# Graph layers: attention-layer weight loads moved from ScalarE's queue to the sync queue, and work reordered at two seams

**Profile.** The page is one execution under the profiler, slowest core; times in us unless marked ns, Lnnn a source line. Parts: engine busy times, 40 slices in busy tenths (PEclk is TensorE's granted clock), DMA queues, the critical chain, the costliest instruction groups (busy, mean ns, idle before and its releaser), DMA issues.

```text
span 516.1 us, 7813 instructions
## 1 busy us (share of the span) xinstructions
PE 496.6 (96%) x2983; PEld 427.2 (83%) x2983; DVE 374.9 (73%) x644; ACT 226.6 (44%) x382; POOL 74.6 (14%) x72
## 2 busy tenths in 40 slices
PE   3999999999999999998999999999999999999996
PEld 2889989988989988997778888888888888878875
DVE  4845886599889999997765556566698878777633
ACT  5765443415966666667732222223233232223211
POOL 1272313100000000000000000000083333322400
PEclk9999999999999999999999999999999999999998
DMA  9872273403013234238911111100022232222211
GB/s 257 225 240 81 79 212 121 136 2 113 2 48 111 83 104 137 81 122 297 302 45 40 41 41 40 41 0 0 1 79 81 81 90 69 81 79 81 76 46 44
DMA packets 22186, 49.15 MB, mean 95 GB/s; under 512 B 4798, under 2 KB 10709, under 8 KB 22018
## 3 DMA queue, kind: packets, MB, share of 16 engines
q1 hardware_dynamic: 20879, 44.66, 29.2%
q10 hardware_dynamic: 1008, 3.67, 2.1%
q0 software_dynamic: 256, 0.26, 0.2%
HBM read 33.05 MB, written 16.85 MB: 97 GB/s over the span
## 4 chain that ended last, share of the span: by engine, by line
PE 85%; DVE 7%; DMA 4%; ACT 2%; issue 1%; SPq 0%; ACTq 0%; DVEq 0%
PE ps L1324 11%; PE ps L1588 9%; PE ps L1589 9%; PE ps L1590 9%; PE ps L1483 8%; PE ps L1569 7%; PE ps L1570 7%; PE ps L1571 7%; PE ps L1393 4%; DMA x_scratch<-xt 2%; PE ps L1412 2%; PE ps L1541 1%; PE ps L1555 1%; DMA xt<-xh_scratch 1%; PE ps L1543 1%; PE ps L1542 1%
## 5 line engine op out<-in xcount | busy, mean ns | idle before, releaser
L1588 PE MATMUL ps<-h_hi,att_hi 125*125 125x512 f32 (+1 forms) x190 | 73.5, 387 | 0.0
L1589 PE MATMUL ps<-h_lo,att_hi 125*125 125x512 f32 (+1 forms) x190 | 72.6, 382 | 0.0
L1590 PE MATMUL ps<-h_hi,att_lo 125*125 125x512 f32 (+1 forms) x190 | 72.5, 382 | 0.0
L1569 PE MATMUL ps<-wg,gT_hi 128*125 128x512 f32 x160 | 63.9, 399 | 0.7 <-DVE wg L1093 0.7
L1570 PE MATMUL ps<-wg,gT_hi 128*125 128x512 f32 x160 | 63.1, 394 | 0.0
L1571 PE MATMUL ps<-wg,gT_lo 128*125 128x512 f32 x160 | 63.0, 394 | 0.0
L1483 PE MATMUL ps<-msg_hi,adj_hi 125*125 125x288 f32 x180 | 50.3, 303 | 0.2 <-ACT adj_hi L594 0.2
L1483 PE MATMUL ps<-msg_lo,adj_hi 125*125 125x286 f32 x180 | 45.9, 295 | 0.0
L469 POOL TENSOR_TENSOR some<-first_att 125x625 f32<-125x625 f32 x1 | 2.4, 2442 | 279.3 <-DVE first_att L1153 279.3
L687 ACT ACTIVATE em<-ps,rinv 125x512 f32<-125x512 f32 (+1 forms) x21 | 14.0, 668 | 64.2 <-DVE hp L1197 64.2
L1590 PEld LDWEIGHTS ps<-h_hi,att_lo 125*125 125x125 f32 x190 | 35.2, 186 | 7.9
(11 more groups left out here) (215 smaller groups left out, 1111.7 us busy)
## 6 DMA issues: line engine op xcount, KB each, us to landing
xt<-in_x SPq DMA_DIRECT2D x10, 448.0 KB
xh_scratch<-xt SPq DMA_DIRECT2D x10, 448.0 KB
xt<-xh_scratch SPq DMA_DIRECT2D x10, 448.0 KB
x_scratch<-xt SPq DMA_DIRECT2D x10, 448.0 KB
x1t<-x_scratch SPq DMA_DIRECT2D x10, 448.0 KB
xr<-x_scratch SPq DMA_DIRECT2D x10, 448.0 KB
out_x<-xr SPq DMA_DIRECT2D x19, 224.0 KB
wg_raw<-in_L_gnn_W ACTq DMA_DIRECT2D x7, 512.0 KB, 8.3
```

The costliest lines, as they stand in the source:

```text
L1569: M.matmul(to, hi, wg[k][:, 0, cut], start=n == 0, stop=False)
L1588: M.matmul(to, hi[:, s, :], h_hi[:, s, cut], start=s == 0, stop=False)
L1589: M.matmul(to, hi[:, s, :], h_lo[:, s, cut], start=False, stop=False)
L1590: return M.matmul(to, lo[:, s, :], h_hi[:, s, cut], start=False, stop=s == TILES - 1)
```

**Old kernel.**

| | before |
|---|---|
| time, median of 3 | 517.11 us (516.56 to 517.95) |
| profiled execution | 517.95 us, span 516.1 us, granted clock 0.997 |
| TensorE busy | 496.6 us (96%) |
| VectorE busy | 374.9 us (73%) |
| ScalarE busy | 226.6 us (44%) |
| DMA, 226 to 236 us | share 0.53, 159 GB/s |
| DMA, 236 to 248 us | share 0.97, 345 GB/s; TensorE busy 10.22 of 12.00 us |
| DMA, 248 to 262 us | share 0.72, 224 GB/s; TensorE busy 13.27 of 14.00 us |
| weight piece 0, sync queue, from issue to landing | 5.0 us |
| weight pieces 1 to 7, ScalarE's queue, median from issue to landing | 8.3 us |
| 262 to 380 us | TensorE busy 118.00 of 118.00 us |

**Reference program.**

```python
# x: 1250 x 1024, 41250 edges (src, dst) sorted by dst, two edge types
h = relu(layernorm(x))
# layer 0: relational convolution, 286 wide
norm = t5_layer_norm(h, ln_weight)
out = norm @ W_root + bias
for r in range(2):
    w = (edge_type == r)
    sums = segment_sum((norm[src] @ W_rel[r]) * w[:, None], dst)
    out = out + sums / maximum(segment_sum(w, dst), 1)[:, None]
x = x + h + elu(out) @ wo
# layer 1: graph attention, 1024 wide
h = relu(layernorm(x)) @ W
e = exp(-leaky_relu((h @ a_l)[src] + (h @ a_r)[dst], 0.1))
h_prime = segment_sum(e[:, None] * h[dst], src) / (segment_sum(e, src)[:, None] + 1e-5)
x = x + elu(h_prime)
```

**Change tried.** Weight pieces 1 to 7 are loaded by the sync queue, after the reload of tile 9 and ahead of the reload of tile 2 for the third stage, and no longer by ScalarE's queue. On ScalarE the first weight split goes ahead of the two square roots, and the remaining splits are grouped differently around the normalisation of tile 1. On VectorE the output addition of tile 7, the deviations, the first split and the split of y change places, and the statistics of tile 2 stand between the splits of pieces 3, 4 and 5, 6. On TensorE the transposes of tile 0 of the third stage come ahead of the y transposes of tile 9 and of the second half of tile 8's output product. In the first stage the transposes of tile 2 come one piece of products earlier, and its copy and subtraction come before the messages of tile 0.

```diff
--- before.py
+++ after.py
@@ -380,6 +380,12 @@
                     sp.wait_ge(S["hot_used"], done(nth(TILES - 1, 0)))
                     load_wg(0)
                 if t == TILES - 2:
+                    sp.wait_ge(S["sum_16"], data(TILES - 1))
+                    for k in range(1, 4):
+                        load_wg(k)
+                    sp.wait_ge(S["s_ps"], data(TILES - 1))
+                    for k in range(4, KT):
+                        load_wg(k)
                     load_x1(2, 0)
                 store_x1(t, t % 2)
                 if t == TILES - 2:
@@ -558,8 +564,8 @@
             norm(2, 0)
             deviation(3, 1)
             norm(3, 1)
+            transposed(2, 0, 1)
             messages(0, 0, 0)
-            transposed(2, 0, 1)
             mean_square(2, 0)
             mean_square(3, 1)
             normed(4, 0, 2)
@@ -625,14 +631,6 @@
                     last = A.activation(yT_hi[0:size, n, :], ps[0:size, 5, n * T:(n + 1) * T], ACT.Copy, bias=-1.0)
                 last.then_inc(S["yT_hi_rdy"], 1)
             act.sem_inc(S["c_used"], 2 * CREDIT)
-
-            def load_wg(k):
-
-                if k == 1:
-                    act.wait_ge(S["sum_16"], data(TILES - 1))
-                if k == 4:
-                    act.wait_ge(S["s_ps"], data(TILES - 1))
-                act.dma_start(wg_raw[k][:], w_gat[k * P:(k + 1) * P, :]).then_inc(S["wg_in"][k], 16)
 
             def split_gat_weights(ks):
                 for k in ORDER[ks.start:ks.stop]:
@@ -752,27 +750,24 @@
                     turned(t - 1, 2)
                     evicted(t, 4)
                 last = tile(TILES - 1)
+                act.wait_ge(S["hot_used"], done(nth(TILES - 1, NG - 1)))
+                split_gat_weights(range(0, 1))
                 deviation2(0, 0)
                 deviation2(1, 1)
-                act.wait_ge(S["hot_used"], done(nth(TILES - 1, NG - 1)))
-                split_gat_weights(range(0, 1))
-                for k in range(1, 4):
-                    load_wg(k)
                 y_split(*tile(TILES - 2))
                 norm2(0, 0)
                 back_to_exp()
-                for k in range(4, KT):
-                    load_wg(k)
                 turned(TILES - 1, 0)
                 elu(*last)
                 turned(TILES - 1, 1)
                 turned(TILES - 1, 2)
                 y_split(*last)
                 transposed2(0, 0, 0)
+                split_gat_weights(range(1, 3))
                 norm2(1, 1)
-                split_gat_weights(range(1, 4))
+                split_gat_weights(range(3, 5))
                 transposed2(1, 1, 0)
-                split_gat_weights(range(4, KT))
+                split_gat_weights(range(5, KT))
                 second_layer()
             with act.If_ne(flag, 0):
                 split_wo()
@@ -783,8 +778,6 @@
                     for b in range(2):
                         for stage in (counts_out, elu, y_split):
                             stage(d * 2 + b, b, d)
-                for k in range(1, KT):
-                    load_wg(k)
                 normed2(0, 0, 0)
                 normed2(1, 1, 0)
                 transposed2(0, 0, 0)
@@ -984,9 +977,9 @@
             mean_square(1)
             deviation(2, 0)
             moments(3, 1, 1)
+            low_parts(2, 0)
             dve.wait_ge(S["bias_in"], 16)
             messages(0, 0, 0)
-            low_parts(2, 0)
             mean_square(2)
             moments(4, 0, 2)
             messages(1, 1, 0)
@@ -1261,23 +1254,24 @@
                 variance2(0, 0)
                 variance2(1, 1)
                 summed(*last)
+                output1(*tile(TILES - 3))
                 deviation2(0, 0)
                 deviation2(1, 1)
-                output1(*tile(TILES - 3))
+                split_gat_weights(range(0, 1))
                 y_split(*before)
-                split_gat_weights(range(0, 1))
                 z_of(*last)
                 y_of(*last)
                 output_half(TILES - 2, 0, 0)
                 y_split(*last)
                 output_half(TILES - 2, 0, 1)
                 transposed2(0, 0, 0)
-                split_gat_weights(range(1, 4))
+                split_gat_weights(range(1, 3))
                 output1(*last)
-                split_gat_weights(range(4, 7))
+                split_gat_weights(range(3, 5))
                 variance2(2, 0)
+                split_gat_weights(range(5, 7))
+                deviation2(2, 0)
                 split_gat_weights(range(7, KT))
-                deviation2(2, 0)
                 transposed2(1, 1, 0)
                 second_layer()
             with dve.If_ne(flag, 0):
@@ -1662,9 +1656,9 @@
                 turned(TILES - 1, 1)
                 output1(0, True)(*before)
                 turned(TILES - 1, 2)
+                transposed2(0, 0, 0)
+                y_transposed(*last)
                 output1(1, True)(*before)
-                y_transposed(*last)
-                transposed2(0, 0, 0)
                 output1(0, True)(*last)
                 output1(1, True)(*last)
                 transposed2(1, 1, 0)
```

**After the run.** The kernel now needs 0.57% more time.

The kernel after takes 519.45 us (median of 6, 518.87 to 521.09); the kernel before, run beside it, 516.82 us (median of 6, 515.93 to 517.95). The ratio is 1.0057, 95% interval 1.0039 to 1.0075: slower by 0.5 to 0.6% (the ratio on record is not the quotient of these two medians, which is 1.0051), where 515.6 us had been forecast.

The account below looks back on a forecast made before the run. TensorE, busy 496.6 of 516.1 us, was taken to bound the kernel almost everywhere. About 1.2 us at the seam and 0.3 us in the first stage made 1.5 us: 517.1 - 1.5 = 515.6 us, between 514.1 and 517.3.

Parts of the forecast that it names:

- turning tile 2 first: First stage: 0.4 us goes on the low part of tile 2; turning that tile first gives back about 0.3 us.
- the way to a slower kernel that the prediction had named: Seam: tile 2's reload lands after 254 us, TensorE starves about 3 us, time 518.8 us; chance of slower 0.11.
- the term of the seam's gain: Seam between the layers: products of the last weight piece, begun at 259.07 us before, start about 1.2 us sooner.
- the chance of 0.11 for slower: Whole kernel: slower 0.11, against 0.46 for faster by over 0.3% and 0.43 for within 0.3%.
- The term for the weights: Sync queue at the seam: weights asked for at about 240 us; 3.67 MB at 345 GB/s arrive by about 251 us.
- the 1.13 us that TensorE lost behind the counts: Seam: ScalarE spends 1.52 us handing out weight loads before evicting the counts; TensorE loses 1.13 us behind that eviction.
- A later split of y of tile 8: Seam: ScalarE's table load starts later, y of tile 8 is split some 0.8 us later, taking back much of 1.13 us.
- The estimate for the store: Sync queue at the seam: tile 7's store, 9.41 us before, takes 4 to 5 us with less traffic beside it.

**Why the prediction was wrong.**

The forecast was a gain of 1.5 us. The change cost 2.6 us, 519.45 against 516.82 us, for two causes that add. The stages meant are the first, which normalises tiles and forms their messages, and the seam, where the last tiles of one layer overlap the first of the next.

**The larger cause is the reordered first stage: 1.5 us of the 2.6.** With that order alone put back the kernel took 517.94 us, and the stretch from the early products of tile 1 to the first product of tile 2 fell from 19.45 to 18.17 us, its length before. (With the second cause undone already it was worth the same, 518.41 against 516.86 us. That it is the larger one is read from the medians; the intervals of the two kernels with one cause undone, 1.0010 to 1.0038 and 1.0019 to 1.0043, overlap.)

The prediction's step was that turning tile 2 first would give back about 0.3 us; this step failed, in sign. The copy that turns tile 2's transposes into its high half writes the buffer that tile 0's products read, so ScalarE waits for the end of those products in either order (3.74 us of idle time ended by them, in the kernel after). Transposes placed ahead of them therefore gain nothing and delay them, the messages, the copy and the subtraction by their own 1.02 us; before, they had run in time that TensorE waited anyway. The kernel before with just these transposes moved showed it: the stretch was 19.06 instead of 18.17 us, and TensorE's wait 1.31 instead of 0.45 us (its time, 517.58 against 516.97 us, is not clear of noise). The other 0.4 us of the stretch came with the order on ScalarE and VectorE, which no run changed alone; as the trace of the kernel after has it, a 1.06 us copy now stands ahead of the 0.74 us messages on ScalarE while VectorE stands idle for either, and so VectorE began 0.23 us later. The prediction had read that TensorE waited 0.4 us for a low half, and looked only at VectorE's two pieces of work; it had not asked what starts the copy.

**The second cause is the late load of tile 2 at the seam, with VectorE's statistics of it ahead of weight halves: 1.0 us.** With the statistics of tile 2 put back behind weight halves 5 and 6, the kernel took 518.41 us, and TensorE's wait for a weight half went from 2.0 us to none. This is the way to a slower kernel that the prediction had named, at 518.8 us: the load stands last behind 3.7 MB of weights on one queue, lands after 254 us (it landed at 255.3), and VectorE's statistics hold the halves 5 to 7.

The mechanism was right. Its size was not: about 3 us of starving were named, 1.97 us were waited in the profile and 1.0 us shows in the median, so that 518.8 us lies near the measured time by luck, with the first cause not in it (and 515.6 and 3 make 518.6). What failed in the forecast itself is the term of the seam's gain, 1.2 us, which assumed that the weights' arrival alone mattered, and the chance of 0.11 for slower as a whole was low. VectorE came to the statistics at about 252 us; by TensorE's wait of 1.97 us, a load that landed by about 253.4 us would still have spared TensorE (an estimate, 255.35 - 1.97). The term for the weights was off too: 3.67 MB were to arrive by 251 us at 345 GB/s, and the last piece was there at 253.8 us, with 291 GB/s from 236 to 248 us and 292 GB/s from 248 to 262 us. That alone cost nothing, since TensorE waited for no half with the statistics put back.

Two runs show that it takes both halves of the change: the kernel before with only the statistics moved up took 516.50 us and did not wait, and the kernel after with the weight loads back on ScalarE's queue did not wait either.

In the kernel before with the early statistics, the load of tile 2 was asked for on the sync queue at 242.33 us, with the weights on ScalarE's queue, and was there by 251.20 us, within 8.9 us. In the kernel after, behind the weights on its own queue, it was asked for at 242.98 us and was there at 255.35 us, 12.4 us later (11.0 to 11.9 us in three other kernels with the loads on that queue). The Trainium skill, DMA: Bandwidth & Descriptors, under Queues, rings and completion order, says that each DMA engine takes turns between the queues that have work for it. By that rule a late small load on a second queue need not wait for all of a bulk one, and these numbers agree, but they do not show it alone: on ScalarE's queue the weights had also been asked for earlier, from 232.5 to 238.4 us instead of 238.6 to 242.9 us. The same page, under Issuing engines are not separate DMA queues, says that all issuers share the same 16 engines. That agrees too: of two kernels without TensorE's wait for a weight half, the one with the loads on the sync queue took 518.41 us and the one with them on ScalarE's 518.56 us.

**What was right, and brought nothing.** ScalarE no longer spends its time handing out loads, and the 1.13 us that TensorE lost behind the counts went away. A later split of y of tile 8 took some of it back, as forecast: 0.33 us ahead of the transposes of the counts. The delay came on VectorE more than on ScalarE, though. Counted from z of tile 8, ScalarE's part of that split began 0.15 us later, and VectorE's ended 1.1 us later, since it now stands behind the deviations, which waited 0.59 us for the later square roots, and behind the 1.22 us subtraction of the first weight piece. The rest was lost to a wait that the prediction did not have: the transposes of the third stage's tile 0 now stand ahead of the second half of tile 8's output product, y of tile 9 can be split only when that product is done (ScalarE 2.27 us idle for it), and TensorE's wait for the low part of y grew from 0.65 to 1.56 us. It is the fault of the first stage once more, as far as the trace goes: 1.02 us of transposes ahead of work that their neighbour waits for. The stretch up to the transposes of the third stage's tile 1 was 21.78 us after and 21.32 us before. The estimate for the store was on the cautious side, 4 to 5 us where 2.72 us was measured.

With both causes undone and all the rest of the change kept, the kernel took 516.86 us, ratio 0.9997 (0.9986 to 1.0007): the rest of the change is worth nothing that can be measured, so the forecast gain of 1.2 us at the seam was not there even without the late load. From z of tile 8 to the transposes of the third stage's tile 2 that kernel took 34.07 us, the kernel before 34.65 us, and two kernels with the seam's loads and TensorE's order of before 33.03 and 33.40 us. One reason is that the seam of the profile before, 13.33 us between the transposes of the third stage's tiles 1 and 2 with a wait of 1.8 us for a reload in it, was 12.02 and 12.01 us in those two kernels, which had the same loads: part of what the prediction meant to win is not lost in every execution. The wait, in the profile before:

```profile
251.75 1.23 DVE L1078 TENSOR_TENSOR xt<-ps,xt 125x1024 f32<-125x1024 f32 x1 [1.79 <-DMA xt<-xh_scratch]
```

**What to carry to other kernels.**

Before work on the critical engine is put earlier, ask what its consumer waits for: if that is something that the moved work now delays, such as the free buffer, the move costs its own length. When loads are put together on one queue, look at the last small load in the line, and keep what waits for it behind the work that does not (with the statistics put behind two more weight halves, the wait for that load was 0.23 us instead of 3.36 us). And compare stretches between events of the same execution, not absolute times of two: here 0.34 us between two starts hid 1.28 us.

**What the runs showed of the hardware that was not expected.**

After TensorE's wait of 1.97 us for a weight half (256.16 to 258.13 us), in the profile of the kernel after, its granted clock fell. Each stretch's columns are: length, busy time and instructions of TensorE, of its weight loads, of VectorE, of ScalarE, of GpSimd; granted clock, DMA share, GB/s:

```profile
254.00:258.00 4.00, 2.16 (x10) 1.40 (x8) 2.51 (x5) 2.44 (x3) 0.00 (x0) 1.00 1.05 290
258.00:260.00 2.00, 1.87 (x6) 1.48 (x7) 1.97 (x5) 0.49 (x1) 0.00 (x0) 0.69 0.86 264
260.00:262.00 2.00, 2.00 (x6) 1.55 (x5) 1.79 (x3) 0.75 (x1) 0.00 (x0) 0.50 0.40 156
262.00:264.00 2.00, 2.00 (x10) 1.54 (x9) 0.00 (x0) 0.00 (x0) 0.00 (x0) 0.95 0.07 20
```

0.50 is 1.2 of 2.4 GHz. One in three of the same products, by its starts, in TensorE's timeline:

```profile
259.05 0.63 PE L1563 MATMUL ps<-wg,gT_hi 128*125 128x512 f32 x1
260.33 0.63 PE L1563 MATMUL ps<-wg,gT_hi 128*125 128x512 f32 x1
261.61 0.63 PE L1563 MATMUL ps<-wg,gT_hi 128*125 128x512 f32 x1
262.57 0.40 PE L1563 MATMUL ps<-wg,gT_hi 128*125 128x512 f32 x1
263.27 0.40 PE L1563 MATMUL ps<-wg,gT_hi 128*125 128x512 f32 x1
```

Three products take 1.28 us at the low level and 0.70 us at the full one. Against 12.06 us without the wait the stretch of the seam was 3.79 us longer, of which 1.97 us is the wait, so clock and restart cost some 1.8 us more. A wait of 1.18 us at the same place in another run left the clock at 1.00. The Trainium skill, TensorE: Matmul & The Clock Gate, Part 1, says that the clock gate goes by how busy TensorE has been of late and that idle time brings it down to 1.2 GHz; the trace agrees, with the rows above. The profiled execution after, 521.14 us, was 1.7 us over its kernel's median, and taking the wait away won only 1.0 us of the median. So the fall probably belongs to some executions and not to the median; how many, no run here shows.
